# Sliced loads between key staging, a norm's scaled rows in PSUM, statistics in place and written-out VectorE loops in a four-layer gated attention and feed-forward kernel

## The diff under test

SyncE issues the raw feed-forward weights right behind the first four tiles of keys, then keys of tiles 4 and 5, and the remaining loads in slices between the keys of tiles 5 to 10. `yg`, the memory norm's scaled rows, lies in PSUM banks 2 and 3, where it was in SBUF (`o_n` and a part of `work`). Every `bn_aggr` writes its two numbers into `mv`, where they went through `mv2` and a copy. VectorE's loops in the last attention, mixing and the one-head attention are written out; TensorE, ScalarE and GpSimd keep theirs.

```diff
@@ -133,7 +133,6 @@
         xn = sb("xn", [P, 2, D])
         xt = sb("xt", [P, 2, 2, P])
         st6 = sb("st6", [P, 2, 6])
-        mv2 = sb("mv2", [P, 2, 2])
         mv = sb("mv", [P, NT, 2])
         var_eps = sb("var_eps", [P, 2])
         rstd = sb("rstd", [P, NT])
@@ -304,7 +303,6 @@
         summ3 = sb("summ3", [P, 3, D], BF16)
         tmp = work[:, 0:1024].rearrange("p (a s d) -> p a s d", a=2, s=2)
         yb = tmp[:, 0]
-        yg = (o_n, tmp[:, 1])
         yst = sb("yst", [P, 2, 2, 4])
         sty = sb("sty", [P, 2, 6])
 
@@ -346,6 +344,8 @@
 
         QT = 9
         EARLY = 4
+
+        yg = [ps[:, 2 + i, :].rearrange("p (s d) -> p s d", s=2) for i in range(2)]
 
         def fuse_bank(e):
             return 6 if e < EARLY else e - EARLY
@@ -410,22 +410,26 @@
             load_ctx(0)
             load_ctx(1)
             stage_attention(sp, 0, 0, KR)
-            load_ctx(2)
-            load_ctx(3)
             sp.dma_start(wgu_raw, a["w_gu"].rearrange("(p o) d -> p o d", p=P)).then_inc(sem("load.ffn0"), 16)
             sp.dma_start(wdn_raw, a["w_dn"].rearrange("(p o) d -> p o d", p=P)).then_inc(sem("load.ffn0"), 16)
+            stage_attention(sp, 0, 4, 6)
+            load_ctx(2)
+            stage_attention(sp, 0, 6, 7)
+            load_ctx(3)
+            stage_attention(sp, 0, 7, 8)
             for dst, name in ((wgu_t, "wgu_t"), (wdn_t[0], "wdn_t0"), (wdn_t[1], "wdn_t1")):
                 sp.dma_start(dst, a[name]).then_inc(sem("load.wt"), 16)
+            stage_attention(sp, 0, 8, 9)
             sp.dma_start(bias_src[:, :], a["bias"]).then_inc(sem("load.bias"), 16)
             for dst, name in ((w_in, "w_in"), (w_out, "w_out"), (wsel, "wsel_c"), (b_in, "b_in"),
                               (b_out, "b_out"), (gam[:, :], "gam"), (bet[:, :], "bet")):
                 sp.dma_start(dst, a[name]).then_inc(sem("load.mem"), 16)
             sp.dma_start(kdec[:, 0:1], a["decay"]).then_inc(sem("load.mem"), 16)
+            stage_attention(sp, 0, 9, 10)
             sp.dma_start(mask_u8, a["mask"]).then_inc(sem("load.mask"), 16)
             for dst, name in ((w3kv, "w3kv"), (qk_c[:, 0:6], "qk_c")):
                 sp.dma_start(dst, a[name]).then_inc(sem("load.w3kv"), 16)
-
-            stage_attention(sp, 0, KR, NT)
+            stage_attention(sp, 0, 10, NT)
             sp.wait_ge(sem("bias.part"), 5)
             for k in range(3):
                 sp.dma_start(rows_bf[32 + k:33 + k, 0:N_BIAS].rearrange("o (p n) -> o p n", p=P),
@@ -1073,10 +1077,6 @@
                 op.then_inc(sem("dve.self"), 1)
                 dve.wait_ge(sem("dve.self"), ns[0])
 
-            def keep_stats(L, t):
-                dve.wait_ge(sem("bn.aggr"), NT * (L - 1) + t + 2)
-                dve.tensor_copy(mv[:, bass.ds(t, 2), :], mv2[:, :, :]).then_inc(sem("stats"), 2)
-
             def norm_x(L, t):
 
                 for u in range(2):
@@ -1099,8 +1099,7 @@
                 dve.wait_ge(sem("bn"), NT * L + t + 2)
                 carry(dve, sem("carried.dve"))
                 for u in range(2):
-                    dve.bn_aggr(mv2[:, u], st6[:, u]).then_inc(sem("bn.aggr"), 1)
-                keep_stats(L, t)
+                    dve.bn_aggr(mv[:, t + u, :], st6[:, u]).then_inc(sem("stats"), 1)
 
             def add_gated(L, t, in0, gate):
 
@@ -1262,11 +1261,8 @@
                             decay_step(t)
                     if not first:
                         tile_stats(1 if A == 0 else 7, t0 - 2, sem(f"resid{L}"))
-                if A == 0:
-                    for t0 in range(0, NT, 2):
-                        body(t0, t0 == 0, t0 == NT - 2)
-                else:
-                    tile_pairs(dve, body)
+                for t0 in range(0, NT, 2):
+                    body(t0, t0 == 0, t0 == NT - 2)
                 add_out(NT - 2, 0)
                 if A == 0:
                     x_scale(0, 0)
@@ -1391,14 +1387,12 @@
                 if t:
                     for u in range(2):
                         dve.wait_ge(sem("bn"), 3 * NT + t + u - 1)
-                        dve.bn_aggr(mv2[:, u], st6[:, u]).then_inc(sem("bn.aggr"), 1)
+                        dve.bn_aggr(mv[:, t - 2 + u, :], st6[:, u]).then_inc(sem("stats"), 1)
                 if t < NT:
                     for u in range(2):
                         dve.wait_ge(sem("mem.aggr"), t + u + 1)
                         dve.scalar_tensor_tensor(yg[t // 2 % 2][:, u], yb[:, u], ys[:, u, 0:1], gam[:, :], ALU.subtract, ALU.mult
                                                  ).then_inc(sem("mem.scaled"), 1)
-                if t:
-                    keep_stats(3, t - 2)
 
 
             norm_x(3, 0)
@@ -1412,7 +1406,8 @@
                 if last:
                     norm_x(4, 0)
                 tile_stats(4, t, sem("resid3"))
-            tile_pairs(dve, mixing)
+            for t in range(0, NT, 2):
+                mixing(t, t == 0, t == NT - 2)
 
 
             def out_l2(t):
@@ -1441,7 +1436,8 @@
                     dve.wait_ge(sem("l2.max"), t + u + 1)
                     dve.tensor_scalar(sc_l2[:, u, 1:2], sc_l2[:, u, 0:1], -(D ** -0.5), None, ALU.mult
                                       ).then_inc(sem("l2.bias"), 1)
-            tile_pairs(dve, attention2)
+            for t in range(0, NT, 2):
+                attention2(t, t == 0, t == NT - 2)
             out_l2(NT - 2)
 
             def route(E, s, rt, place):
```

## The computation

```python
x = x + tanh(g_xattn[0]) * causal_attention_16_heads(layernorm(x), ctx, ctx)
x = x + tanh(g_ffn[0])   * quantised_ffn(layernorm(x), w_gate_up, w_down)   # rows and weights rounded to 127 levels
x = x + tanh(g_xattn[1]) * memory(layernorm(x), ctx, ...)                   # below
x = x + tanh(g_ffn[1])   * mixing(layernorm(x), factors, bias)              # one 256x256 product
x = x + tanh(g_xattn[2]) * one_head_attention(layernorm(x), ctx, mask)
x = x + tanh(g_ffn[2])   * top_2_of_8_experts(layernorm(x), ...)
x = x + tanh(g_xattn[3]) * attention_16_heads(layernorm(x), ctx, ...)
x = x + tanh(g_ffn[3])   * top_2_of_7_experts(layernorm(x), ...)

def memory(Z, kv, ...):          # summary: one row for each sequence
    y = Z + summary
    mu, var = mean(y), mean((y - mu) ** 2)
    return (y - mu) / sqrt(var + 1e-5) * gamma + beta
```

## Where the time went without the edit

| | |
|---|---|
| median of 3 runs | 956.62 us (954.14 to 960.34) |
| the profiled execution: its time, its span | 952.04 us, 950.2 us |
| TensorE matmul busy | 784.2 us (83%) |
| VectorE busy | 609.7 us (64%) |
| ScalarE, GpSimd busy | 422.2 us (44%), 356.2 us (37%) |
| mean granted TensorE clock | 0.882 |
| chain that ended last | TensorE 53%, VectorE 16%, issue 8%, SyncE's queue 6%, GpSimd 6%, ScalarE 6%, DMA 4% |

### One profiled run, no edit

The page is one execution under the profiler, slowest core; times in us unless marked ns, Lnnn a source line. Parts: engine busy times, 40 slices in busy tenths (PEclk is TensorE's granted clock), DMA queues, the critical chain, the costliest instruction groups (busy, mean ns, idle before and its releaser), DMA issues.

```text
span 950.2 us, 16486 instructions
## 1 busy us (share of the span) xinstructions
PE 784.2 (83%) x4525; PEld 504.5 (53%) x4525; DVE 609.7 (64%) x1445; ACT 422.2 (44%) x921; POOL 356.2 (37%) x619
## 2 busy tenths in 40 slices
PE   3939997887884188988989988899996989999980
PEld 2415554444442055667668856566664745666650
DVE  5729997678876967558232246488885776444445
ACT  3516665557771012323137747566664223333320
POOL 5000263345556523026837756100002583233330
PEclk9969999989995588555999997899999599999995
DMA  6461307999108880032535536100003122222217
GB/s 198 158 222 24 85 18 228 301 297 314 31 1 335 284 246 1 0 135 99 160 103 156 153 106 208 26 19 20 19 4 133 51 86 82 65 83 87 84 38 265
DMA packets 90650, 116.98 MB, mean 123 GB/s; under 512 B 12437, under 2 KB 81208, under 8 KB 89290
## 3 DMA queue, kind: packets, MB, share of 16 engines
q1 hardware_dynamic: 83802, 99.14, 34.2%
q0 software_dynamic: 6768, 16.86, 5.0%
HBM read 55.03 MB, written 58.43 MB: 119 GB/s over the span
## 4 chain that ended last, share of the span: by engine, by line
PE 53%; DVE 16%; issue 8%; SPq 6%; POOL 6%; ACT 6%; DMA 4%; DVEq 0%; ACTq 0%; POOLq 0%
PE ps L2153 9%; PE ps L2173 5%; PE ps L1739 4%; PE ps L1729 4%; PE ps L2044 4%; POOL x_rows L582 3%; SPq L386 3%; PE ps L1750 2%; PE ps L2062 2%; PE ps L1932 2%; PE ps L2002 2%; PE ps L2037 2%; PE ps L1775 2%; PE ps L2120 2%; PE ps L1949 2%
## 5 line engine op out<-in xcount | busy, mean ns | idle before, releaser
L812 ACT ACTIVATE probs_t<-ps 128x1024 f32<-128x1024 f32 x64 | 65.5, 1024 | 73.7 <-PE ps L1739 73.7
L1202 DVE TENSOR_REDUCE row_max<-ps 128x8 f32<-128x1024 f32 x64 | 77.8, 1215 | 19.2 <-PE ps L1729 17.2
L1208 DVE TENSOR_TENSOR work<-ps,row_max 128x1024 f32<-128x1024 f32 x64 | 77.5, 1211 | 2.3
L1596 DVE TENSOR_TENSOR ctx_cols<-ps,ctx_rows 128x512 f32<-128x512 f32 x54 | 37.3, 691 | 59.5 <-PE ps L2153 59.4
L1058 ACT ACTIVATE ctx_cols<-ctx_cols 128x256 f32<-128x256 f32 x54 | 22.5, 417 | 117.0 <-DVE ctx_cols L1596 111.6
L1739 PE MATMUL ps<-ident,work 128*128 128x128 f32 x512 | 70.0, 280 | 2.4 <-ACT work L806 2.1
L2153 PE MATMUL ps<-early,xt 128*128 x152 | 71.5, 593 | 0.0
L623 POOL DMA_INDIRECT y_rows<-ctx_cols,w2d x38 | 37.3, 981 | 81.5 <-DMA y_rows<-ctx_cols,w2d 45.2
L1739 PEld LDWEIGHTS ps<-ident,work 128*128 128x128 f32 x512 | 56.7, 142 | 17.4 <-ACT work L806 12.0
L2173 PE MATMUL ps<-early,ctx_cols 128*128 (+1 forms) x216 | 55.9, 381 | 5.6 <-ACT ctx_cols L1063 5.6
L2173 PEld LDWEIGHTS ps<-early,ctx_cols 128*128 128x128 f32 x216 | 40.6, 190 | 34.7 <-issue 24.6
(11 more groups left out here) (328 smaller groups left out, 1976.9 us busy)
## 6 DMA issues: line engine op xcount, KB each, us to landing
x_rows<-pad_row SPq DMA_DIRECT2D x1, 17415.0 KB, 67.6
work<-x_rows SPq DMA_DIRECT2D x77, 129.0 KB
x_rows<-pad_row SPq DMA_DIRECT2D x1, 7740.0 KB, 35.2
x_rows<-pad_row SPq DMA_DIRECT2D x1, 7611.0 KB, 92.8
early<-in_w3st SPq DMA_DIRECT2D x8, 512.0 KB
work<-y_rows SPq DMA_DIRECT2D x16, 256.0 KB, 2.9
early<-y_rows SPq DMA_DIRECT2D x8, 512.0 KB, 7.5
late<-in_w2u SPq DMA_DIRECT2D x1, 2304.0 KB, 10.2
```

Source lines behind the costliest of these rows:

```text
L812: act.activation(probs_t[:, :, :], ps[:, 4:6, :], ACT.Copy).then_inc(sem("att.evac"), 1)
L1202: dve.tensor_reduce(row_max[:, u, 8 * c:8 * c + 8], scores(c), AX.X, ALU.max).then_inc(sem("att.max"), 1)
L1208: dve.tensor_tensor(probs[:, u, c, :].rearrange("p (h k) -> p h k", k=P), scores(c), row_max[:, u, 8 * c:8 * c + 8].unsqueeze(2).to_broadc ...
L1596: dve.tensor_tensor(s3[:, i % 2], bank(i % 2), b_up[:, e], ALU.add).then_inc(sem("m3.sum"), 1)
```

## Timing with the edit

New time over old: 0.9693, so faster.

The changed kernel takes 928.48 us (median of 4 runs, 918.63 to 931.99), the kernel before 955.38 us (954.01 to 960.34). The ratio is 0.9693, with a 95% interval of 0.9605 to 0.9781. The profiled execution took 931.5 us, its span is 929.7 us (before: 952.04 and 950.2).

A forecast was written before the change was run, and what follows sets the result against it. VectorE was taken to set the pace in the first attention and memory stage, TensorE in the one-head attention; 14 + 5.4 + 1.5 + 2 + 2, about 25 us, from 956.6 gave 932 us, range 923 to 942.

The forecast's parts named there:

- The two waits at the head: First attention: VectorE's waits of 5.84 us (raw weights) and 11.34 us (tile 4's scores), most of 17.2 us to go.
- The part given back: First attention: SyncE, with little slack, reaches the wait before tile 11 some microseconds late; 14 us taken from here.
- The memory stage: Memory stage: VectorE's last addition goes from 867 to 479 ns with an operand in PSUM, some 14 of 16; 5.4 us.
- The copies: Copies of statistics into mv: 204 ns in the mean, 11.4 us in all, of which 1.5 us lie on the path.
- Mixing: Mixing: each loop pass idles 0.57 us at the branch; about 0.3 us a pass comes free, 2 us.
- The one-head attention: One-head attention: TensorE sets the time, so nothing gained.
- The last attention: Last attention: VectorE delays TensorE about once a pass; removing that gives 2 us.
- The way to end slower: Keys of tiles 9 to 11 late, 17 us wait back, loops' instruction fetching delays VectorE: about 965 us; over 1% slower 0.02.

## Afterwards

### Why the prediction was right, and which of its terms were not

The forecast was 932 us; the kernel took 928.5 against 955.4. The main cause of the gain is SyncE's order of issue, which sends the keys of tile 4 out from 38.30 us, where they went behind all loads from 54.85 us: with the new order of loads alone the kernel took 943.9 us against 955.0, and the first feed-forward began at 145.0 us in place of 156.4. The scaled rows in PSUM alone gave 948.4 us, and statistics in place with written-out loops, without the other two, 944.6 us. The three gains (11.2, 6.7 and 10.5 us) add up to 28.3 us, where the whole change shows 26.9. The third of them was forecast at 5.5 us (1.5 + 2 + 2), and these terms don't explain it: the written-out loops alone gave 8.8 us (946.5 against 955.3), in the profiled execution nearly all of it by TensorE's clock.

**The two waits at the head** (5.84 us for the raw weights, 11.34 us for tile 4's keys): right. They shrank to 0.17 us, and VectorE came 18.0 us ahead at tile 4.

**The part given back** because SyncE, busy with loads, comes late to the stores of the weights' scales: right in kind, too small in size. The forecast took 14 us from this place, and 11.5 were left. SyncE reached the stores of the scales 7.7 us after they were ready (88.44 against 80.76 us), the keys of tile 11 followed the stores in its stream, and VectorE waited 1.15 and 6.13 us. With twelve of the loads issued by GpSimd at tile 5 instead, SyncE was on time (82.53 us), both waits were gone and the feed-forward began at 137.8 us; that kernel took 916.5 us. With the scales' round trip through memory moved to GpSimd and the loads left where they were, the first feed-forward began no earlier (144.7 us against 144.9; 916.6 to 932.9 us in four runs): the two broadcasts then ran beside the keys of tile 10, whose last transfer took 8.29 us instead of 1.8, and VectorE waited 6.92 us there. So the loads in SyncE's stream set off the loss of 6.5 us, but issuing time is only part of it. With the twelve loads moved away the scores of tile 11 were read 6.2 us earlier: 3.5 us because the last key went out earlier, 1.3 because its transfer took 1.92 us and not 3.26, and 1.4 because TensorE then worked at full clock where it had been at half. The moved loads were also transferred some 13 to 19 us earlier, and the share of that isn't shown.

**The memory stage**, 5.4 us forecast: right. The stage is 6.4 us shorter, 5.6 of it with the placement in PSUM alone. An addition takes 476 ns in place of 764 and 867 ns (the forecast took 867 for 14 of the 16, where it is the mean of eight; eight at 867 and eight at 764 against 476 ns give the same 5.4 us), and it was the overlap with GpSimd's additions that had stretched it: before, the one pair that had no GpSimd work beside it took 0.94 us with both tensors in SBUF.

**The copies** of the statistics, 1.5 us on the path: not confirmed in size. In the first attention with in-place statistics and written-out loops 0.7 us was gained. One copy had taken 1.61 us beside GpSimd's rounding, and that stretch is gone; but the additions of the attention's output that meet the rounding change too, and not by the copies alone: the two longest took 1.69 and 1.43 us before, 2.09 and 1.83 in the changed kernel, 2.10 and 1.52 with the new order of loads and the copies kept (0.47 without the rounding). The copies may have counted in stages that got no term. Three kernels without them took 131.4 to 132.9 us for the first feed-forward and 181.0 to 181.7 for the stretch of experts and queries, and the four kernels with them 133.4 to 136.0 and 182.9 to 184.9; but the changed kernel, without them, took 135.0 and 184.1, and the clock differs too (0.89 against 0.87 to 0.88 in the second stretch). Whether copy or clock did it is open. By the medians the copies are worth 1.9 us (946.5 with the loops alone, 944.6 with both), which is within the spread of the runs.

**Mixing**, 2 us: the mechanism was right and the sum was not reached. A pass went from 3.76 to 3.46 us, 0.3 us as forecast, also with the loops alone and the copy kept. But the second 4 us of the stage ran at a granted clock of 0.62 where they had run at 0.98 before, so the stage is only 0.4 us shorter. With the old loops and such a low start (0.53 and 0.64) it took 35.2 us in two other kernels, against 33.5, so at like clock 1.7 of the 2 us are there.

**The one-head attention**, forecast "nothing" because TensorE sets its time: this step failed. The stage was 3.4 us shorter. The forecast took TensorE's clock in that stage as given, and it isn't: TensorE's granted clock fell to half (from 2.4 to 1.2 GHz) some 8 us into the stage before and some 14 us into it in the changed kernel. The stage took 50.3 us in a kernel that changed only the memory stage (granted clock 0.69 in the stage), 52.7, 54.7 and 54.7 us in three kernels that had the written-out loops and a low clock (0.57, 0.50 and 0.50), and 45.7 us in the one with the loops alone, where the clock stayed mostly up (0.89). The length follows the clock. A link to the loops is possible and not shown: with them alone six of ten runs had a mean clock of 0.895 or more, and none of 15 runs of the kernel before had over 0.887; but with the old loops and the rows in PSUM six of ten runs had over 0.887 as well, one of them 0.895. What makes the clock fall sooner or later was not found.

**The last attention**, 2 us because VectorE was to delay TensorE once a pass: the step failed in size. The stage went from 128.7 to 128.4 us, and with the loops alone it took 128.8. TensorE is busy 118 of these 128 us; the branch and the copy had delayed it by little.

**The way to end slower**, about 965 us by keys that come late one after the other and by written-out loops that delay VectorE: it didn't come. The waits for the late keys were 7.3 us and not 17, and no delay by the loops shows (a pass of mixing takes 3.46 us against 3.76). No row gives the price of the loops that would have led to 965 us.

In the profiled pair the terms come to 20.5 us and not 25: 2.5 us too much at the head, 1.5 for the copies, 1.6 in mixing and 1.7 in the last attention, 1.0 and 3.4 too little in memory and one-head attention, and 1.5 us lost in the stages without a term. The median moved 6 us more than that pair (26.9 against 20.5); the profiled execution of before was quicker than the median of its kernel, that of after slower. So the total came out closer than its terms did, by misses of opposite sign and by the clock of the execution that was profiled: that part of the hit is luck.

### What to carry to other kernels

When one engine issues both the bulk loads and the small transfers that a stage lives on, count its time by the issue: here 0.64 us a key DMA and 0.47 us a load as a rule, 37 us for the keys of seven tiles. Putting the loads between the keys removes the wait behind them, but a hand-over in the same stream then comes late; here twelve loads given to an idle engine brought the first feed-forward 7.1 us forward. An operand moved to PSUM paid in an instruction that has two tensors in SBUF and overlaps GpSimd's elementwise work: 0.77 us of 1.63 for a pair, where a pair without such an overlap took 0.94.

### What the runs showed of the hardware that wasn't expected

- A transfer of 16 KB took 8.29 us beside two broadcasts of 832 KB from another queue, against a median of 1.8 us.
- A load can cost SyncE far more than its usual 0.43 us. With 21 loads in one row SyncE spent 17.85 us on them (37.00 to 54.85 us), as four of them took 1.08 to 3.43 us each (over 1 us each in every kernel here with that order); sliced between the keys the same 21 took 11.2 us. So some 6.6 of the 17.85 us that the keys of tile 4 had stood behind were no fixed cost of the loads. Why they are slow in a row isn't shown. The same load before and in the changed kernel:

```profile
48.42 3.43 SPq L422 DMA_DIRECT2D wgb<-in_bet  x1
```

```profile
73.24 0.43 SPq L426 DMA_DIRECT2D wgb<-in_bet  x1
```

- After VectorE's wait for tile 11 TensorE's clock was down as well: from 100 to 110 us it was 0.66 in the mean, and the first four score products after the wait took 2.08 us where they take 1.13 at full clock. The two waits were 7.3 us, but with the twelve loads moved away the stretch from the scales to the feed-forward is 8.8 us shorter (64.4 to 55.6); the low clock after the wait is the part of the rest that the trace shows. When the clock fell TensorE stood still, waiting 5.53 us for the keys.
- The same program varies by its clock: the changed kernel ran in 918.6 us at a mean granted clock of 0.911 and in 931.5 us at 0.888. A stage that sits at the edge, as the one-head attention here (45.7 to 54.7 us), can hide or fake a gain of several us.
